# Pair distances: 13 of 25 tiles of each block rooted on ScalarE, the other half transposed on TensorE, and the logarithm taken in the neighbour sums

## What was changed

Block `n` keeps its own tile and the 12 that follow it, cyclically: only these 13 are clipped, rooted, joined and stored as they are. The 12 other than its own are also transposed on TensorE in three groups of four, two blocks later, through a new eighth bank of PSUM; ScalarE copies them to SBUF, and they are stored as a column of tiles, in pieces of 128 numbers. The products, the penalties and the minimum still cover all 25 tiles, the minimum in two instructions in place of seven. What is stored is the sum of the roots, before the logarithm; the logarithm is taken in `near_sums` on ScalarE, between the load and the subtraction. GpSimd's copy of the left operand is gone, the loops over the blocks are written out, and the row of nearest distances is made in groups of four tiles instead of one by one. The lines that the change removes are seen in the code above and left out here.

```diff
+FOURS = [(b, min(b + 4, NBK)) for b in range(0, NBK, 4)]
+HALF = NBK // 2
+OWN = (HALF + 1) * P
+def own_pieces(n):
+    lo, hi = n, n + HALF + 1
+    if hi <= NBK:
+        cut = min(max(4 * PARTS[0][1], lo), hi)
+        runs = [(0, lo, cut), (1, cut, hi)]
+    else:
+        runs = [(0, 0, hi - NBK), (1, lo, NBK)]
+    return [r for r in runs if r[1] < r[2]]
+def own_tiles(n):
+    return [j for _, lo, hi in own_pieces(n) for j in range(lo, hi)]
+def runs_of(tiles):
+    runs = []
+    for i, j in enumerate(tiles):
+        if runs and runs[-1][1] + runs[-1][2] == j:
+            runs[-1][2] += 1
+        else:
+            runs.append([i, j, 1])
+    return runs
...
+        m = sb("pd_m", [P, 2, OWN])
+        out = sb("pd_out", [P, 3, OWN])
+        across = sb("pd_across", [P, 2, HALF, P])
...
+        tr = ps("pd_tr", [P, BANK])
...
+                def load(n):
+                    if n >= 2:
+                        sp.wait_ge(penned, n - 1)
+                    sp.dma_start(half[:, n % 2, :], d["halves"][n * P:(n + 1) * P, :]).then_inc(loaded[n % 2], 16)
+                def store(n):
+                    sp.wait_ge(fixed, n + 1)
+                    at = 0
+                    for c, lo, hi in own_pieces(n):
+                        w = (hi - lo) * P
+                        sp.dma_start(d["near"][n * P:(n + 1) * P, lo * P:hi * P],
+                                     out[:, n % 3, at:at + w]).then_inc(stored[n % 3], 16)
+                        at += w
+                def store_turned(n):
+                    sp.wait_ge(evacuated, GROUPS * (n + 1))
+                    for i, j, w in runs_of(others[n]):
+                        sp.dma_start(d["near"].rearrange("(j p) c -> p j c", p=P)[:, j:j + w, n * P:(n + 1) * P],
+                                     across[:, n % 2, i:i + w, :]).then_inc(turned_stored[n % 2], 16)
...
+                def products(n, c):
+                    if n >= 1:
+                        pe.wait_ge(lowered, 2 * (n - 1) + c + 1)
+                    for i in range(*PARTS[c]):
+                        a, w = SPANS[i]
+                        nc.tensor.matmul(dn[:, i, 0:w], k["hT"][0:W66, 1, n * P:(n + 1) * P],
+                                         k["hT"][0:W66, 0, a:a + w], start=True, stop=True).then_inc(prods, 1)
+                def penalties(n, c):
+                    if (n, c) in clips:
+                        pe.wait_ge(clipped, clips[n, c])
+                    pe.wait_ge(penned, n + 1)
+                    for i in range(*PARTS[c]):
+                        a, w = SPANS[i]
+                        nc.tensor.matmul(dn[:, i, 0:w], far[:, :], pen[:, n % 2, a:a + w],
                                          start=False, stop=True, skip_group_check=True).then_inc(raised, 1)
-                over_blocks(pe, body)
-                pe.wait_ge(lowered, NS * (NBK + 1))
+                def turn(n, g):
+                    pe.wait_ge(joined, n + 1)
+                    pe.wait_ge(evacuated, GROUPS * n + g)
+                    for q, j in enumerate(others[n][4 * g:4 * g + 4]):
+                        last = nc.tensor.transpose(tr[:, q * P:(q + 1) * P], out[:, n % 3, place(n, j)], k["ident"][:, :])
+                    last.then_inc(turned, 1)
+                for n in range(NBK):
+                    products(n, 0)
+                    products(n, 1)
+                    if n >= 2:
+                        turn(n - 2, 0)
+                    penalties(n, 0)
+                    if n >= 2:
+                        turn(n - 2, 1)
+                    penalties(n, 1)
+                    if n >= 2:
+                        turn(n - 2, 2)
...
+                for g, (lo, hi) in enumerate(FOURS):
+                    if g >= 2:
+                        pe.wait_ge(top_taken, g - 1)
+                    for b in range(lo, hi):
+                        last = nc.tensor.transpose(tp[:, g % 2, (b - lo) * P:(b - lo + 1) * P],
+                                                   top[:, b * P:(b + 1) * P], k["ident"][:, :])
+                    last.then_inc(top_turned, 1)
...
-                with act.Fori(0, NBK // 2) as h:
-                    roots(h, 1)
-                    logarithms(h, 0)
-                    roots(h + 1, 0)
-                    logarithms(h, 1)
-                logarithms(NBK // 2, 0)
+                def evacuate(n, g):
+                    if n >= 2 and g == 0:
+                        act.wait_ge(turned_stored[n % 2], 16 * sum(turned_stores_of(i) for i in range(n % 2, n, 2)))
+                    act.wait_ge(turned, GROUPS * n + g + 1)
+                    nc.scalar.copy(across[:, n % 2, 4 * g:4 * g + 4, :], tr[:, :].rearrange("p (a b) -> p a b", b=P))\
+                      .then_inc(evacuated, 1)
+                def root_above(n):
+                    if n >= 3:
+                        act.wait_ge(stored[n % 3], 16 * sum(stores_of(i) for i in range(n % 3, n, 3)))
+                        act.wait_ge(turned, GROUPS * (n - 2))
+                    act.wait_ge(clipped, clips[n, own_pieces(n)[-1][0]])
+                    nc.scalar.activation(out[:, n % 3, :], m[:, n % 2, :], ACT.Sqrt, bias=1.0).then_inc(root, 1)
+                def root_of(n):
+                    act.wait_ge(root, 2 * n + 1)
+                    nc.scalar.sqrt(m[:, n % 2, :], m[:, n % 2, :]).then_inc(root, 1)
+                for n in range(NBK):
+                    if n >= 2:
+                        evacuate(n - 2, 0)
+                        evacuate(n - 2, 1)
+                    root_above(n)
+                    if n >= 2:
+                        evacuate(n - 2, 2)
+                    root_of(n)
...
+                def clip(n, c):
+                    at = 0
+                    for part, lo, hi in own_pieces(n):
+                        w = (hi - lo) * P
+                        if part == c:
+                            if n >= 2:
+                                dve.wait_ge(joined, n - 1)
+                            dve.wait_ge(prods, NS * n + (hi - 1) // 4 + 1)
+                            V.tensor_scalar(m[:, n % 2, at:at + w], flat[:, lo * P:hi * P], M_MIN, M_MAX,
+                                            ALU.max, ALU.min).then_inc(clipped, 1)
+                        at += w
+                def join(n):
+                    dve.wait_ge(root, 2 * n + 2)
+                    V.tensor_tensor(out[:, n % 3, :], out[:, n % 3, :], m[:, n % 2, :], ALU.add).then_inc(joined, 1)
...
+                def own(n):
+                    dve.wait_ge(joined, n + 1)
+                    V.tensor_tensor(out[:, n % 3, place(n, n)], out[:, n % 3, place(n, n)], own_most[:, :],
+                                    ALU.min).then_inc(fixed, 1)
...
+                    dve.wait_ge(raised, NS * n + PARTS[c][1])
+                    V.tensor_tensor(top[:, cs], top[:, cs], flat[:, cs], ALU.min).then_inc(lowered, 1)
...
+                penalty(0)
+                for n in range(NBK):
+                    clip(n, 0)
+                    if n >= 1:
+                        join(n - 1)
+                    clip(n, 1)
+                    if n >= 1:
+                        own(n - 1)
+                    lower(n, 0)
+                    lower(n, 1)
+                    own_lower(n)
+                    if n + 1 < NBK:
+                        penalty(n + 1)
...
+                for g, (lo, hi) in enumerate(FOURS):
+                    dve.wait_ge(top_turned, g + 1)
+                    V.tensor_reduce(topc[:, 0, lo:hi], tp[:, g % 2, 0:(hi - lo) * P].rearrange("p (b e) -> p b e", e=P),
+                                    AX.X, ALU.min).then_inc(top_taken, 1)
...
+                for g, (lo, hi) in enumerate(FOURS):
+                    if g >= 2:
+                        dve.wait_ge(row, g - 1)
+                    V.tensor_tensor(dg[:, g % 2, 0:(hi - lo) * P].rearrange("p (b e) -> p b e", e=P),
+                                    k["ident"][:, :].unsqueeze(1).to_broadcast([P, hi - lo, P]),
+                                    topc[:, 0, lo:hi].unsqueeze(2).to_broadcast([P, hi - lo, P]),
                                     ALU.mult).then_inc(diag, 1)
...
+                def logarithm(h, s, c):
+                    cs = columns(c)
+                    act.wait_ge(near_loaded[s], 16 * h + 16)
+                    nc.scalar.activation(near[:, s, cs], near[:, s, cs], ACT.Ln).then_inc(logged[s], 1)
+                def exponential(h, s, c):
+                    cs = columns(c)
+                    act.wait_ge(zed[s], 2 * h + c + 1)
+                    nc.scalar.activation(z[:, s, cs], z[:, s, cs], ACT.Exp, scale=k["cc"][:, 4:5]).then_inc(exped[s], 1)
+                nc.scalar.preload_act_table_set("natural_log_exp_and_others")
+                for c in range(2):
+                    logarithm(0, 0, c)
+                with act.Fori(0, NBK // 2) as h:
+                    for s in range(2):
+                        for c in range(2):
+                            logarithm(h + s, 1 - s, c)
```

(165 more changed lines are left out.)

45 lines of the change are left out of this document (5 added, 40 removed).

## What the kernel has to compute

```python
u, v = -hh[row], hh[col]
nu, nv, duv = jnp.sum(u * u, axis=1), jnp.sum(v * v, axis=1), jnp.sum(u * v, axis=1)
coef1 = 1.0 + 2.0 * c0 * duv + c0 * nv
coef2 = 1.0 - c0 * nu
den = 1.0 + 2.0 * c0 * duv + c0 * c0 * nu * nv
ma = (coef1[:, None] * u + coef2[:, None] * v) / den[:, None]
rn = jnp.sqrt(jnp.sum(ma * ma, axis=1))
e = -2.0 / sqrt_c0 * jnp.arctanh(jnp.clip(sqrt_c0 * rn, 1e-08, CLIP))
e_max = jax.ops.segment_max(e, row, num_segments=N)
ex = jnp.exp(e - e_max[row])
denom = jax.ops.segment_sum(ex, row, num_segments=N)
attention = ex / (denom[row] + 1e-16)
...
att_log_h = jax.ops.segment_sum(sqrt_c0 * attention[:, None] * log_h[col], row, num_segments=N)
```

## The kernel as it stood

| | |
|---|---|
| time, median of 3 runs | 2897.1 us (2884.19 to 2897.8) |
| profiled execution: time, span | 2897.33 us, 2895.6 us |
| busy over the span | PE 1849.4, DVE 2075.9, ACT 1779.5, POOL 990.2 us |
| stretch 560 to 925 us (the blocks of `pair_distances`) | PE 303.34, DVE 337.22, ACT 293.68 us busy; granted clock 0.62; 165 GB/s |
| stretch 925 to 962 us (its end) | PE 28.86, DVE 15.41, ACT 10.94 us busy; clock 0.59 |
| stretch 962 to 1186 us (`near_sums`) | PE 155.73, DVE 173.82, ACT 94.47 us busy; clock 0.90; 351 GB/s |

### Profiler output for the unedited kernel

The page is one execution under the profiler, slowest core; times in us unless marked ns, Lnnn a source line. Parts: engine busy times, 40 slices in busy tenths (PEclk is TensorE's granted clock), DMA queues, the critical chain, the costliest instruction groups (busy, mean ns, idle before and its releaser), DMA issues. The chain is left out here.

```text
span 2895.6 us, 37087 instructions
## 1 busy us (share of the span) xinstructions
PE 1849.4 (64%) x7042; PEld 1038.3 (36%) x7043; DVE 2075.9 (72%) x3735; ACT 1779.5 (61%) x2320; POOL 990.2 (34%) x985
## 2 busy tenths in 40 slices
PE   2466665497986676389566666666666666640746
PEld 1144343333332222133334433343443443420746
DVE  4699896799998677668447776777777777757434
ACT  0077777378886444279268787788788787850010
POOL 1000000000000011011067777777777777743000
PEclk8688887556566799789667787787777777755868
DMA  2044445134453799269056666666666666640716
GB/s 89 24 153 170 170 170 185 48 136 170 175 186 148 311 359 367 96 227 314 26 147 197 194 196 190 191 195 201 189 203 198 188 204 185 203 136 18 287 71 225
DMA packets 306959, 517.08 MB, mean 179 GB/s; under 512 B 41378, under 2 KB 239858, under 8 KB 297258
## 3 DMA queue, kind: packets, MB, share of 16 engines
q1 hardware_dynamic: 273002, 421.04, 41.9%
q0 software_dynamic: 26720, 54.65, 8.0%
q10 hardware_dynamic: 7200, 40.96, 3.7%
HBM read 282.58 MB, written 236.39 MB: 179 GB/s over the span
## 5 line engine op out<-in xcount | busy, mean ns | idle before, releaser
L1812 POOL DMA_INDIRECT es_got<-w,es_idx x808 | 846.4, 1048 | 342.1 <-issue 334.8
L1948 PE MATMUL en_pv<-en_sq,avg 128*128 128x512 f32 x202 | 187.4, 1027 | 356.3 <-ACT en_sq L2055 356.3
L1411 PE MATMUL acc<-src_hot,dst_hot 128*128 128x401 f16 x1008 | 227.6, 393 | 127.1 <-DVE src_hot L1383 96.1
L812 PE MATMUL pd_dn<-hT,pd_lhs 66*128 66x512 f32 (+1 forms) x350 | 233.2, 846 | 23.5 <-DVE pd_top L915 18.3
L1383 DVE TENSOR_SCALAR src_hot<-iota,col_key 128x400 f16<-128x400 f16 x1008 | 248.1, 320 | 0.0
L1411 PEld LDWEIGHTS acc<-src_hot,dst_hot 128*128 128x128 f16 x1008 | 149.6, 150 | 205.5 <-issue 185.4
L2083 ACT COPY es_rows<-es_rp 128x512 f32<-128x512 f32 x202 | 118.2, 585 | 150.2 <-PE es_rp L1930 147.6
L2012 DVE TENSOR_TENSOR es_lg<-es_dn,es_w2p 128x512 f32<-128x512 f32 x101 | 69.4, 688 | 193.9 <-PE es_w2p L1904 190.8
L1068 PE MATMUL ns_acc<-ns_w,ns_val 128*65 128x512 f32 (+1 forms) x350 | 159.3, 606 | 70.9 <-DVE ns_w L1028 70.9
L1948 PEld LDWEIGHTS en_pv<-en_sq,avg 128*128 128x128 f32 x202 | 41.8, 258 | 375.3 <-issue 362.8
L1930 PE MATMUL es_rp<-ident,es_s 128*128 128x128 f32 x808 | 159.6, 333 | 6.8 <-DVE es_s L2040 4.5
(11 more groups left out here) (500 smaller groups left out, 4549.5 us busy)
## 6 DMA issues: line engine op xcount, KB each, us to landing
rows<-es_rows SPq DMA_DIRECT2D x202, 256.0 KB, 2.7
counts_part<-cbuf SPq DMA_DIRECT2D x50, 800.0 KB, 3.7
near<-pd_out SPq DMA_DIRECT2D x25, 1600.0 KB, 6.2
ns_near<-near SPq DMA_DIRECT2D x25, 1600.0 KB, 10.1
ns_cnt<-counts_part SPq DMA_DIRECT2D x25, 1600.0 KB, 6.9
n_ct<-turned ACTq DMA_DIRECT2D x50, 800.0 KB, 6.1
lg_plane<-es_lg SPq DMA_DIRECT2D x101, 256.0 KB
top_plane<-es_mx SPq DMA_DIRECT2D x101, 256.0 KB
```

Of the source, the lines that this page charges most:

```text
L812: nc.tensor.matmul(dn[:, i, 0:w], lhs[:, s, :], k["hT"][0:W66, 0, a:a + w], start=True, stop=True).then_inc(prods, 1)
L1411: last = nc.tensor.matmul(flat[:, bass.ds(places[i], PART + 1)], dst_hot[:, s, :, i], src_hot[:, s, i, 0:PART + 1], start=False, stop=Fals ...
L1812: pool.indirect_dma_start(got[:, s, t, half * 2 * F:(half + 1) * 2 * F], None, d["w23"], bass.IndirectOffsetOnAxis(ap=idx[:, s, half, t:t ...
L1948: nc.tensor.matmul(pv[:, :], avg[:, :], sq[:, :], start=True, stop=True).then_inc(var, 1)
```

## A guess before measuring

VectorE was taken to set the pace of the pair distances (13.8 us a block, 346 us for 25). From 2897 us, 76 for the blocks and 12 for the nearest row come off, 15 for neighbour sums is added: 2824 us, range 2775 to 2890.

## Timing with the edit

Run time went down by 3.3%.

The changed kernel took 2798.98 us (median of 4 runs, 2793.26 to 2808.07) against 2897.45 us for the kernel before: ratio 0.9665, 95% interval 0.9617 to 0.9713. The profiled execution took 2800.78 us, its span is 2798.9 us.

A forecast was written before the change was run, and what follows sets the result against it.

The forecast's parts named there:

- the time of the blocks: Pair distances: clipping and joining only 13 of 25 tiles shortens the 25 blocks; the sum takes off 76 us.
- the 76 us that the sum takes off: Pair distances: the saving entered for the 25 blocks in 2897 - 76 - 12 + 15 = 2824 us.
- 9.8 us with waits: Pair distances: length of a changed block including waits, as the distance product has one set of banks; 245 us in all.
- the 9.5 that were forecast: Pair distances: VectorE's work per changed block in us: clipping 1.95, joining 1.9, lowering 3.5, the rest 2.1.
- The doubt that TensorE keeps up: Pair distances: the 245 us for the blocks hold only if TensorE keeps up, and it may not.
- The end of the stage: Row of nearest distances at the stage's end: working by fours instead of singly saves 12 us.
- The neighbour sums: Neighbour sums: the logarithm ahead of the subtraction uses up VectorE's slack and delays loads; 0.6 us a block, 15 us more.
- The table traffic: Both stages: table traffic gets shorter but is off the path; no saving counted.
- The DMA engines: Turned stores: pieces are only 512 bytes, but the DMA engines are lightly used there; no cost counted.
- The other side: Whole kernel: the outcome that the change makes it slower, chance 0.14.

## Review

### Why the prediction was right, and where a term of it was off

The prediction was 2824 us (2775 to 2890) with 0.81 for faster; the time was 2799 us.

- **The main cause.** The kernel became 98 us faster because VectorE, which sets the length of a block in the pair distances, has 107.6 us less to do: it was busy 331.9 us in the 25 blocks and is busy 224.3 us, after clipping and joining only 13 of 25 tiles and taking the minimum in two instructions in place of seven. The clips went from 100.9 to 50.7 us, the joins from 90.7 to 47.0, the minimum from 96.7 to 88.7. The blocks went from 352.0 to 242.1 us. Once the clock is at 1.00, a block takes 9.06 us on average, and VectorE is busy 97% of it, TensorE 94%. That VectorE's work alone would have this price with the clock held is read from these busy times; no run gave the work back at a clock of 1.00.
- **The condition.** That gain needs TensorE's clock to stay at 1.00, and in this kernel the transposes keep it there. With the transposes left out the clock in the blocks was 0.64 from 621 us on and the kernel took 2861.5 us; with transposes of the identity in their place, used by nobody, it took 2801.0 us at a clock of 0.99. Some 60 of the 98 us hang on this. In the same kernel without the transposes a block at a clock of 0.91 lasted 9.2 us and the next, at 0.59, 14.2 us.
- **The clock is not the gain itself.** The kernel before with 36 idle transposes a block ran its blocks at a clock of 0.97 and took 2896.9 us (ratio 0.9980, 0.9952 to 1.0008): there VectorE has 13.3 us of work a block (331.9 / 25). With TensorE at 0.50 a block was 14.0 us long there (591.70 to 605.69 us, TensorE 98% busy in the first 75 us), so a higher clock gained little.
- **The term that was mis-sized: the time of the blocks.** No run shows the 76 us that the sum takes off for them; the blocks went from 352.0 to 242.1 us, 109.9 us less, which is 34 us more. Some 6 us of that is the base: the prediction counts from 346 us, VectorE's durations added up, where the blocks had lasted 352.0. Some 14 us is the block itself: it allowed 9.8 us with waits, 245 us in all, if TensorE keeps up. In the run in which the clock rose in the first block (the one with the logarithm left out, whose blocks have the same code) they took 230.5 us. The durations of VectorE's instructions add up to 9.3 us a block, near the 9.5 that were forecast, but consecutive ones overlap, and thirteen of 21 blocks take 8.96 us. The last 13 us are TensorE: 346 less 76 is 270, so that 25 us above the 245 were allowed for its not keeping up, and the lower clock cost 11.6 (242.1 - 230.5), as the clock rose in the third block, at about 610 us, and was at 1.00 from 620 us on. It rose in the first block in one trace, in the third in another of the same code, and after 75 us in the kernel before.
- **TensorE's clock.** The doubt that TensorE keeps up was right where its clock fell: in the changed kernel without the transposes VectorE then stood 5.18 us before a clip, waiting for the products. The clock fell there after waits of 1.05 and 0.98 us, and in the kernel before after waits of 2.40 and 1.88 us. The transposes are issued between the products and the penalties, where TensorE had waited for the clips. Each took 0.27 us at 0.50 (1.06 / 4) and 0.15 us at 1.00 (0.61 / 4), and from 620 us on TensorE was busy 183.79 of 195 us.
- **The end of the stage.** Forecast 12 us less by working in fours; measured 38.3 to 26.8 us, 11.5 less. 10.2 us of what is left is VectorE's wait for the first load of the neighbour sums and its logarithm.
- **The neighbour sums.** Forecast 15 us more; measured 13.5 (224.8 to 238.3 us). With the logarithm left out they took 221.7 us. The cause given holds: VectorE's wait before the subtraction went from 56.4 to 71.9 us, 0.6 us a block, as the logarithm stands between the load and the subtraction, and the next load waits for that subtraction. The table traffic did get shorter: in the blocks before ScalarE loaded a table 48 times (568 to 921 us), 1283 ns each, and not once from 568 to 815 us of the changed kernel.
- **The DMA engines.** They were called lightly used, and the short pieces dismissed. They did not become the limit, but they came nearer to it than that: share 0.79 of the time at 263 GB/s, with 43131 packets in 195 us (620 to 815 us), from 0.47 at 174 GB/s, with 5588 packets in 275 us (646 to 921 us of the kernel before).
- **The other side**, a slower kernel (0.14), did not come about; a fall of the clock is what led there in one run. When VectorE was given two more additions a block (87.7 us in all), the clock fell to 0.64 and the kernel took 2955.6 us, 156.6 us more than the changed kernel and slower than the kernel before; a block took 15.8 us.
- Not forecast: 3.8 us ahead of the blocks and 7.4 us behind the neighbour sums, in code that is unchanged. No run was made on them, and they are within what the same code varies by: the first clip starts between 568.8 and 582.5 us in the traces here, and four executions of the changed kernel lie 15 us apart. They took back 11 of the 34 us by which the blocks did better than forecast.

### What to carry to other kernels

When work is taken off the engine that sets the pace, work out how long a block then is with the clock up and with it down: 9.2 us (at 0.91) and 14.2 us (at 0.59) here without the transposes, of which the second is no better than the 14.1 us (352.0 / 25) of the kernel before. Work put into TensorE's idle time can pay by the clock alone, here 60.5 us (2861.54 to 2801.02); before adding or removing such work, read the granted clock of the stretch and the wait in front of TensorE's longest run. Test such a link with work that nobody needs: the same transposes on the identity told in one run that here it is the occupation, not the data, that matters (2801.0 us with them, 2799.0 us with the data).

### What the runs showed of the hardware that was not expected

- TensorE's clock fell after waits of 1 us. With the transposes left out, TensorE waited 1.05 us before the last penalties of a block and 0.98 us before the next products, and these took 10.24 us, at a clock of 0.54; in another block of the same run, after waits of 1.08 and 0.98 us, they took 5.64 us, at 1.00. With two more additions a block on VectorE, the products took 10.13 us after a wait of 1.81 us, at 0.55. There 3.5 us of VectorE's work a block cost 6.1 us ((394.8 - 242.1) / 25).
- TensorE busy is not the same as the clock being high. The kernel before was 98% busy at 0.50 for 75 us. In the changed kernel the first two blocks, which have no transposes yet, ran at 0.50 with TensorE busy 21.25 of 22 us.
- The clock also rose with no transposes before it: in the first block with the logarithm left out of the neighbour sums (the same code in the blocks), and after 51 us, in the fourth block, with the transposes left out. In the changed kernel it rose among the first transposes. What decides the moment, no run here shows; what the transposes do in the changed kernel is to keep the clock up (1.00 from 620 us on, against 0.64 without them).
- With 12 idle transposes a block in the slower kernel the clock was 0.72, with 36 it was 0.97, while TensorE was busy for less of the time than without them (298.99 and 290.82 of 355 us, against 301.25 of 356).
- The stores of 128 numbers in a row, 768 KB at a time, landed after 4.4 us (median), the whole rows of 1600 KB of the kernel before after 6.2 us.
